# An order of its own for each engine in a chunked recurrence, in place of a common grid of 32 slots

## The chip, the cores and the metric

The program runs on all 8 cores of one Trainium2 chip. Each core runs the same instructions on its own 512 tokens and on what lies ahead of them; the cores do not talk to each other. The metric is the device time of the slowest core, in microseconds. A core has a matrix engine (TensorE, PE in the rows), VectorE (DVE), ScalarE (ACT), GpSimd (POOL) and the queue of SyncE (SP). Each engine takes its instructions strictly in the order of its own stream, and waits for the others through counting semaphores.

## The reference, cut to what matters

A block of two parts. The second (six windowed attention layers, each with a gated feed-forward) is not touched by the change. The first holds a recurrence over 2048 tokens and 8 heads with 64 keys and 64 values:

```
mem   = 0.9 * mem + drive_t;  spike = mem > 0.5;  mem = mem - 0.5 * spike
alpha = sigmoid(a_t + asp * spike)        # 1 where a head has no spike
beta  = sigmoid(b_t + sum(spike * bsp))   # 0 where a head has no spike
s     = s * alpha
s     = s + (beta * k_t) x (v_t - k_t . s)
out_t = q_t . s
```

Around it stand a short convolution, the projections to q, k, v, drive, alpha and beta, norms of q and k, a norm per head and an output projection with a gate.

## The kernel before

`recurrence` works on the tokens in 16 groups of 128 (`NG = 16`), feature dimension on the 128 partitions. A group is 8 pairs of chunks of 8 tokens. Its work has five parts, each a Python function per engine that takes a group `g` and a slot `u`, and issues what that engine does there:

- `fronts(g)`: projections k, v, q and the drive of the next group, their squares and norms; on ScalarE also `read_drive` and `seed`, which start the threshold bounds.
- `compare(g)`, `follow(g)` (VectorE alone): the spikes. 32 links a group, each a compare against 15 thresholds and then a scan, one after the other because each reads what the one before wrote. `pair_bounds`, `triple_bounds` and `thresholds` build the thresholds; `spikes` makes the spikes from the kept resets.
- `elements(g)`: alpha and beta, their logarithms (`al`, `be`), the running sums `ex` on VectorE, the four exponentials on ScalarE (`ea`, `eb`, `gm`, `p8`, semaphore `exps`), and on GpSimd the products `ka`, `kb`, `kab`, `kd`, `kcb`, and `qa`, `qc` for groups with an output.
- `matrices(g)`: per chunk pair a small triangular matrix is inverted by powers: `mt`, `mm`, `m2`, `p1`, `v1`, `tt`, then the corner and `wx` (W by head), all as 32x32 products with TensorE, and copies and masks between; `vbr`, `kcr`, `kdx` are transposed rows of v, k and k-decay, each copied out of PSUM by ScalarE in four quarters (`by_half`).
- `state(g)`: 8 steps. TensorE: u from `tt`, `wx` and the state; VectorE: `ux` (L1304); TensorE: the state product (L749); VectorE: the sum that makes the new state (L1310). GpSimd makes the decayed state that this sum adds (L553, rc_state_decayed). `output(g)` for the last 6 groups: products with q, head norm, transposes, projection.

What follows what is fixed by `periods`: a common grid. In period `p` the engines work at `state(p)`, `matrices(p+1)`, `elements(p+2)`, `compare/follow/fronts(p+3)` and `output(p-1)`, and every engine goes through the same 32 slots:

```
for p in range(-3, NG + 1):
    for u in range(2 * STEPS):
        state(p, u); compare(p + 3, u); matrices(p + 1, u); follow(p + 3, u)
        elements(p + 2, u); fronts(p + 3, u); output(p - 1, u)
```

(shortened: each call has a guard on its group). State step t has slots 4t to 4t+3: u at 4t, `ux` at 4t+1, product at 4t+2, sum at 4t+3. The alpha copy is `elements` slot 12 of ScalarE, the gate slot 11, beta's sigmoid slot 10, the `kdx` quarters slot 11 of `matrices`. PSUM has eight banks; CHAIN, KB, MAT0 and MAT1 are each used by many products in turn within a period. Before the periods, between about 53 and 83 us, stands the output gate's own small computation.

## Time and profile before

| | |
|---|---|
| median of 3 runs | 1717.41 us (1715.32 to 1718.33) |
| profiled execution | 1721.26 us |
| span of its slowest core (core 4) | 1719.5 us |
| spans of all cores | 1699.0 to 1719.5 us |
| mean granted TensorE clock per core | 0.795 to 0.813 of full speed |
| share of the span: TensorE, VectorE, ScalarE, GpSimd | 75%, 74%, 51%, 40% |
| chain that ended last | PE 23%, DVE 11%, issue 4%, ACT 4% |

A row of the waits names who waited, for whom, how long in total, how often, and the longest. A row of the timeline has the start, the time to the end of the (merged) instructions, the engine and the line. The granted clock is 1.00 at 2.4 GHz and 0.50 at 1.2 GHz. A busy TensorE is one with matmuls under way, not one at its peak.

### The profile page before, as it was taken

How to read it: one execution, taken by the hardware profiler on the slowest of the kernel's cores; microseconds unless marked ns; L12 is line 12 of the kernel's file. 1: busy time of each engine (PE TensorE's matmuls, PEld its weight loads, DVE VectorE, ACT ScalarE, POOL GpSimd, SP SyncE). 2: the span in 40 equal slices, each digit the busy share in tenths (PEclk: the TensorE clock that was granted, in tenths of full speed). 3: DMA queues.
4: the chain of work that ended last, by engine and by line, in shares of the span. 5: the costliest groups of instructions: out<-in, count | busy, mean ns of one | idle time of the engine just before them, and what ended most of it. 6: DMA issues, size and time to landing. Idle time of an engine off the chain costs nothing. (4 is left out here: it accounts for less than half of the span.)

```text
span 1719.5 us, 53922 instructions; the slowest of 8 cores (1699.0 to 1719.5 us)
## 1 busy us (share of the span) xinstructions
PE 1295.6 (75%) x22822; PEld 944.2 (55%) x22822; DVE 1274.7 (74%) x3092; ACT 877.9 (51%) x1774; POOL 689.0 (40%) x678
## 2 busy tenths in 40 slices
PE   3235777778877887888875478888878888888885
PEld 1124555556655666666642156565556565566664
DVE  5487877777778887773223599999789999998861
ACT  4234544444445555554212256666656666666552
POOL 0324555555555565566100243344334333333320
PEclk9566677776778688888656589999999999988775
DMA  1200000000000000000001300031020030120000
GB/s 48 55 1 2 3 3 3 3 3 2 3 3 3 3 4 3 4 3 4 3 21 45 92 22 26 26 90 38 26 90 26 26 91 26 33 84 26 14 26 19
DMA packets 23361, 43.15 MB, mean 25 GB/s; under 512 B 4849, under 2 KB 15537, under 8 KB 22354
## 3 DMA queue, kind: packets, MB, share of 16 engines
q1 hardware_dynamic: 23122, 39.71, 7.9%
q8 instruction: 181, 2.97, 0.7%
q14 instruction: 58, 0.48, 0.1%
HBM read 22.27 MB, written 0.26 MB: 13 GB/s over the span
## 5 line engine op out<-in xcount | busy, mean ns | idle before, releaser
L1707 PE MATMUL ps<-layer_wqkv,xs 128*128 128x512 f32 x392 | 201.8, 641 | 21.9 <-POOL xs L1666 12.2
L1291 DVE TENSOR_TENSOR_SCAN ps<-small_consts,ps 128x64 f32<-128x64 f32 x512 | 149.6, 292 | 22.0 <-DVE rc_resets L1239 0.5
L553 POOL TENSOR_TENSOR rc_state_decayed<-rc_state,rc_p 128x256 f32<-128x256 f32 x128 | 81.8, 639 | 135.1 <-DVE rc_state L1310 134.1
L1757 PE MATMUL ps<-kt,qt 128*64 128x64 f32 x2048 | 88.2, 251 | 57.9 <-ACT kt L1879 57.9
L1691 POOL TENSOR_TENSOR pr<-pr,rs 128x1024 f32<-128x1024 f32 x32 | 60.8, 1901 | 151.6 <-DVE rs L2033 151.6
L1272 DVE TENSOR_TENSOR ps<-rc_thresholds,ps 128x60 f32<-128x60 f32 x512 | 112.3, 219 | 11.9 <-DVE ps L1291 0.5
L1757 PEld LDWEIGHTS ps<-kt,qt 128*64 128x64 f32 x2048 | 79.7, 162 | 74.0 <-issue 74.0
L1664 POOL COPY xs<-xa 64x160 f32<-64x160 f32 x33 | 10.3, 311 | 267.0 <-PE ps L1707 197.5
L1707 PEld LDWEIGHTS ps<-layer_wqkv,xs 128*128 128x128 f32 x392 | 72.1, 202 | 81.5 <-issue 79.1
L1901 ACT ACTIVATE pt<-ps 64x512 f32<-64x512 f32 x128 | 75.7, 591 | 67.6 <-PE ps L1769 65.6
L1310 DVE TENSOR_TENSOR rc_state<-rc_state_decayed,ps 128x256 f32<-128x256 f32 x128 | 53.3, 416 | 68.9 <-PE ps L749 66.7
L706 PE MATMUL ps<-conv_out,rc_w 128*128 128x128 f32 x304 | 77.6, 420 | 25.2 <-ACT rc_k_raw L1104 18.6
L749 PE MATMUL ps<-rc_ux,rc_kd_rows 32*64 32x128 f32 x1024 | 73.2, 366 | 30.3 <-DVE rc_ux L1304 30.1
L1853 ACT ACTIVATE squares<-ps 128x1024 f32<-128x1024 f32 x65 | 66.4, 1021 | 51.7 <-PE ps L1707 51.6
L1304 DVE TENSOR_TENSOR rc_ux<-ps,small_consts 128x128 f32<-128x128 f32 x128 | 36.4, 284 | 72.0 <-PE ps L740 71.9
L706 PE MATMUL ps<-leaky_conv,rc_w 128*128 128x128 f32 x128 | 35.7, 435 | 64.5 <-ACT rc_al L1141 37.2
L1685 POOL TENSOR_TENSOR kr<-kr,k_parts 128x1024 f32<-128x1024 f32 x33 | 77.7, 2355 | 16.1 <-DVE k_parts L1968 13.8
L1681 POOL TENSOR_TENSOR qr<-qr,q_parts 128x1024 f32<-128x1024 f32 x32 | 77.1, 2409 | 17.6 <-DVE q_parts L1968 17.6
L706 PEld LDWEIGHTS ps<-conv_out,rc_w 128*128 128x128 f32 x304 | 63.7, 303 | 35.2 <-ACT rc_k_raw L1104 24.8
L2008 DVE TENSOR_REDUCE rn<-squares 128x16 f32<-128x1024 f32 x65 | 78.5, 1207 | 0.0
L1867 ACT ACTIVATE qt<-ps 64x1024 f32<-64x1024 f32 x64 | 65.2, 1018 | 24.9 <-PE ps L1732 24.1
L728 PE MATMUL ps<-rc_vbr,rc_tt 32*32 32x64 f32 x1024 | 47.8, 264 | 37.8 <-DVE rc_state L1310 36.0
(320 smaller groups left out, 3733.8 us busy)
## 6 DMA issues: line engine op xcount, KB each, us to landing
vs<-vs SPq DMA_DIRECT2D x33, 384.0 KB, 3.5
layer_wqkv<-in_wqkv SPq DMA_DIRECT2D x6, 1536.0 KB, 9.2
vs<-vs SPq DMA_DIRECT2D x32, 128.0 KB, 3.4
layer_wo_pairs<-in_wo SPq DMA_DIRECT2D x6, 512.0 KB, 9.4
layer_w<-in_w SPq DMA_DIRECT2D x6, 341.0 KB, 8.2
layer_w<-in_w SPq DMA_DIRECT2D x6, 192.0 KB, 6.9
x_stream<-in_x SPq DMA_DIRECT2D x4, 256.0 KB, 7.2
gate_wff<-in_L_attn_Wff SPq DMA_DIRECT2D x3, 256.0 KB, 4.3
```

The lines of the kernel that those rows point to most:

```text
L553: return pool.tensor_tensor(out, x, y, ALU.mult)
L706: ins = pe.matmul(slot(bank(bank_n), m), weights[:, P * m:P * m + P], x, start=True, stop=True)
L749: ins = pe.matmul(ps[HALF[k // 2], DS + k % 2, 0:2 * DK], kdx[QUAD[k], par, t, :], ux[QUAD[k]].rearrange("p m v -> p (m v)"), start=True, ...
L1272: dve.tensor_tensor(at_link(k)[:, :, :, 1:], of_block, at_link(k)[:, :, :, 0:1].broadcast_to([P, 2, 2, NTH]), ALU.is_gt).then_inc(q["above ...
L1291: dve.tensor_tensor_scan(links[:, to:to + SCAN], s.ratios, links[:, link(k):link(k) + SCAN], 0.0, ALU.mult, ALU.add).then_inc(q["resets"], 1)
L1681: pool.tensor_tensor(qr[:], qr[:], t2[:], ALU.add).then_inc(q["q_added"], 1)
L1685: pool.tensor_tensor(kr[:], kr[:], t3[:], ALU.add).then_inc(q["k_added"], 1)
L1707: ins = pe.matmul(ps[:, bank0 + m, :], xs[:, j % 2, HALO:HALO + TILE], wqkv[:, l % 2, col + 512 * m:col + 512 * m + 512], start=True, stop ...
L1757: ins = pe.matmul(ps[HALF[k], S0 + f, 64 * m:64 * m + 64], qt[:, m, n, :], kt[:, m, WIN * n:WIN * n + 2 * WIN], start=True, stop=True)
L1853: act.activation(sq[:, k, :], two(QK0), ACT.Square).then_inc(q[("q_squared", "k_squared")[k]], 1)
L1901: act.activation(pt[HALF[f], 4 * h:4 * h + 4, :, f, :].rearrange("p m n i -> p (m n) i"), ps[HALF[f], O0 + h, :].rearrange("p (n i) -> p n ...
L2008: own(dve.tensor_reduce(dst, heads(sq[:, k, :]), AX_X, ALU.add))
```

## The change

`periods` goes. Each engine gets a list of calls of its own, run for each `p` from `FIRST_PERIOD` to `LAST_PERIOD`; `run` skips a call whose group does not exist. The instructions of a period stay the same. Some calls are split, so that their pieces can stand apart: `by_half` into its quarters (`matrices` 40 to 51 on ScalarE), the threshold functions into `future(g, 0..11)`, the exponent sums into eight pieces (`elements` 17 to 20 and 34 to 38 of VectorE), `kd`'s chunk scaling (33), `qa` (33), the mask of `bx` (33), the products of `bt` (33, 34). Calls that relied on an earlier one in the common order now wait by themselves (`ka_ready`, `kb_ready` are new semaphores, and some thirty waits on old ones are added).

```
+        FIRST_PERIOD, LAST_PERIOD = -6, NG + 3
+
+        def run(part, g, u):
+
+            if 0 <= g < NG:
+                part(g, u)
...
                     elif u == 24:
+                        pool.wait_ge(q["ka_ready"], g + 1)
+                        pool.wait_ge(q["gated"], 2 * g + 1)
+                        if g >= 1:
+                            pool.wait_ge(q["mt_mm"], g)
                         times(kab[:], ka[:], be[:]).then_inc(q["kab_ready"], 1)
...
+                elif 40 <= u < 44:
...
+                        by_half(vbr[:, g % 2], q["vrow_in"], u - 40, -1.0)
...
+                    elif u in (35, 36):
+                        k = u - 34
+                        own(dve.tensor_tensor(exr[:, :, 4 + k], exr[:, :, 3 + k], alr[:, :, 4 + k], ALU.add))
```

GpSimd's list in full, one call per line in the change, here run together:

```
elements(p,23) state(p-2,24) elements(p,22) elements(p,25) elements(p,24) state(p-2,28)
elements(p,33) elements(p,26) elements(p,28) elements(p,27) state(p-1,0) matrices(p,5)
elements(p+1,2) elements(p+1,3) state(p-1,4) matrices(p,6) matrices(p,33) elements(p+1,9)
state(p-1,8) elements(p+1,13) state(p-1,12) elements(p+1,12) elements(p+1,16)
elements(p+1,15) state(p-1,16) matrices(p,7) elements(p+1,4) state(p-1,20)
```

ScalarE's, from its second step of the state on (g = p - 1 for the state):

```
state(p-1,2) fronts(p+2,1) output(p-2,3) elements(p+1,4) elements(p+1,8) output(p-2,7)
state(p-1,6) matrices(p,40) (41) (42) (43) elements(p+1,11) elements(p+1,12) matrices(p,7)
elements(p+1,10) output(p-2,14) state(p-1,10) matrices(p,44) output(p-2,17)
elements(p+1,15) state(p-1,14) matrices(p,45); and in the next round first
fronts(p+1,15), matrices(p-1,46) (47) ... (13) ... (48) (49) (50) (51)
```

TensorE's, first half:

```
matrices(p-1,23) elements(p+1,2) state(p-2,30) output(p-2,0) matrices(p,0) state(p-1,0)
output(p-2,1) matrices(p,1) (2) state(p-1,2) matrices(p,3) elements(p+1,4) (5) (6) (7)
state(p-1,4) matrices(p,4) elements(p+1,8) (9) (10) state(p-1,6) elements(p+1,11)
matrices(p,5) (6) state(p-1,8) output(p-2,12) fronts(p+2,13) output(p-2,13) state(p-1,10)
```

In its second half the k projection (`fronts` 23, 24), v's (26, 27) and the sums of squares (28, 29) stand close together, between `state` 18 and 24, with `matrices` 14, 15, 33, 34 among them.

VectorE's list has 132 calls. Round about the state steps 2 and 3, and from the last exponent sum to the last state sum:

```
state(p,9) follow(p+3,10) compare(p+3,11) follow(p+3,11) state(p,11) compare(p+3,12)
follow(p+3,12) later(p+3,11) compare(p+3,13) follow(p+3,13) compare(p+3,14) state(p,13)
matrices(p+1,10) follow(p+3,14) compare(p+3,15) state(p,15)
...
elements(p+2,38) spikes(p+3,1) compare(p+3,21) later(p+4,3) follow(p+3,21) spikes(p+3,2)
later(p+4,4) compare(p+3,22) state(p,23) follow(p+3,22) matrices(p+1,16) compare(p+3,23)
later(p+4,5) state(p,25) matrices(p+1,17) follow(p+3,23) matrices(p+1,14) compare(p+3,24)
follow(p+3,24) state(p,27) compare(p+3,25) follow(p+3,25) matrices(p+1,22) compare(p+3,26)
next round: follow(p+2,26) state(p-1,29) compare(p+2,27) follow(p+2,27) compare(p+2,28)
follow(p+2,28) compare(p+2,29) follow(p+2,29) elements(p+2,3) compare(p+2,30) state(p-1,31)
```

`later` is `future` without the six pieces of group 0 that stand ahead of the loop. A `spikes` piece has two instructions, a `follow` with number 3 modulo 4 also a copy.

## Rows read from the trace of the kernel before

**Rows 1.** Windows by stage: time, busy (instructions) per engine, TensorE clock, DMA.
```profile
86.00:141.85 55.85, 20.18 (x200) 16.81 (x200) 47.14 (x187) 19.66 (x49) 17.18 (x14) 0.63 0.00 1
141.85:538.49 396.64, 304.42 (x7873) 231.69 (x7874) 307.38 (x1183) 184.72 (x479) 210.24 (x218) 0.72 0.01 3
538.49:818.23 279.74, 235.06 (x6868) 180.84 (x6872) 197.87 (x712) 150.29 (x387) 167.80 (x173) 0.81 0.01 4
818.23:892.00 73.77, 59.77 (x1592) 43.20 (x1589) 20.18 (x49) 16.61 (x49) 11.71 (x19) 0.59 0.01 3
```

**Rows 2.** Timeline of VectorE (start, us): first and tenth of 16 rc_mt.
```profile
141.85 0.43 DVE L1314 COPY_PREDICATED rc_mt<-small_consts,ps 128x256 f32<-128x256 uint32 x1
...
538.49 0.44 DVE L1314 COPY_PREDICATED rc_mt<-small_consts,ps 128x256 f32<-128x256 uint32 x1
```

**Rows 3.** Waits of VectorE, 226.16 to 538.49: total us, times, longest.
```profile
DVE rc_state L1310 <- PE ps L749: 31.5, 16, 4.1
DVE rc_ux L1304 <- PE ps L740: 15.1, 15, 1.4
DVE rc_tt L1344 <- PE ps L689: 6.2, 7, 0.9
```

**Rows 4.** Waits of TensorE, the same stretch.
```profile
PE ps L706 <- ACT rc_al L1141: 20.7, 7, 3.1
```

**Rows 5.** Windows cut from one plain period, columns as in rows 1.
```profile
360.31:376.90 16.59, 12.32 (x354) 9.17 (x354) 13.68 (x51) 10.09 (x26) 7.63 (x10) 0.99 0.01 3
376.90:400.40 23.50, 19.29 (x411) 14.75 (x412) 17.57 (x68) 7.28 (x21) 15.62 (x15) 0.50 0.01 2
400.40:404.60 4.20, 2.92 (x134) 1.93 (x133) 3.19 (x15) 2.98 (x7) 0.61 (x1) 1.00 0.02 4
...
390.40:400.40 10.00, 9.95 (x139) 7.94 (x140) 7.93 (x26) 2.79 (x8) 8.06 (x8) 0.50 0.01 2
```

**Rows 6.** Timeline of TensorE: the same state product at either clock.
```profile
365.68 0.45 PE L749 MATMUL ps<-rc_ux,rc_kd_rows 32*64 32x128 f32 x8 [0.30 <-DVE rc_ux L1304]
...
378.38 0.70 PE L749 MATMUL ps<-rc_ux,rc_kd_rows 32*64 32x128 f32 x8
```

**Rows 7.** Timeline, 388.9 to 397: from ex ready to rc_kd.
```profile
388.96 0.28 DVE L1384 TENSOR_TENSOR rc_p<-rc_lg,rc_ex 128x64 f32<-128x64 f32 x1
...
390.47 0.24 ACT L1150 ACTIVATE rc_p<-rc_p 128x64 f32<-128x64 f32 x1
...
390.79 1.40 POOL L553 TENSOR_TENSOR rc_ka<-rc_kn,rc_ea 128x512 f32<-128x512 f32 x1 [3.45 <-ACT rc_p L1150]
...
392.27 1.27 POOL L553 TENSOR_TENSOR rc_kb<-rc_kn,rc_eb 128x512 f32<-128x512 f32 x1
...
393.61 0.87 POOL L553 TENSOR_TENSOR rc_state_decayed<-rc_state,rc_p 128x256 f32<-128x256 f32 x1
...
394.45 1.64 POOL L553 TENSOR_TENSOR rc_kab<-rc_ka,rc_be 128x512 f32<-128x512 f32 x1
...
396.05 1.15 POOL L553 TENSOR_TENSOR rc_kd<-rc_kb,rc_ea 128x512 f32<-128x512 f32 x1
```

**Rows 8.** Groups of VectorE in plain periods (busy, mean ns), and min/median/max overall.
```profile
L1232 DVE TENSOR_TENSOR rc_thresholds<-rc_bounds_of,rc_thresholds 128x448 f32<-128x448 f32 x18 | 18.2, 1012 | 0.0
...
L1214 DVE TENSOR_TENSOR rc_bounds_of<-rc_bounds,rc_bounds_of 128x64 f32<-128x64 f32 x18 | 9.3, 519 | 0.0
...
L1232 DVE TENSOR_TENSOR rc_thresholds<-rc_bounds_of,rc_thresholds x32: 607/608/1524, 60.9 to 737.3; 128x448 f32<-128x448 f32 x32
...
L1214 DVE TENSOR_TENSOR rc_bounds_of<-rc_bounds,rc_bounds_of x32: 231/249/1201, 59.7 to 731.3; 128x64 f32<-128x64 f32 x32
```

**Rows 9.** Timeline of VectorE, last state steps of the tail.
```profile
882.61 0.42 DVE L1310 TENSOR_TENSOR rc_state<-rc_state_decayed,ps 128x256 f32<-128x256 f32 x1 [0.90 <-PE ps L749]
884.60 0.29 DVE L1304 TENSOR_TENSOR rc_ux<-ps,small_consts 128x128 f32<-128x128 f32 x1 [1.57 <-PE ps L740]
885.79 0.42 DVE L1310 TENSOR_TENSOR rc_state<-rc_state_decayed,ps 128x256 f32<-128x256 f32 x1 [0.90 <-PE ps L749]
```

More of the change, by code:

```diff
@@ L680, in _ @@
                 gate_parts()
-                periods(state, matrices, elements, idle, idle)
+                for p in range(FIRST_PERIOD, LAST_PERIOD):
+                    run(elements, p, 23)
+                    run(state, p - 2, 24)
+                    run(elements, p, 22)
+                    run(elements, p, 25)
+                    run(elements, p, 24)
+                    run(state, p - 2, 28)
+                    run(elements, p, 33)
+                    run(elements, p, 26)
+                    run(elements, p, 28)
+                    run(elements, p, 27)
+                    run(state, p - 1, 0)
+                    run(matrices, p, 5)
+                    run(elements, p + 1, 2)
+                    run(elements, p + 1, 3)
+                    run(state, p - 1, 4)
+                    run(matrices, p, 6)
+                    run(matrices, p, 33)
+                    run(elements, p + 1, 9)
+                    run(state, p - 1, 8)
+                    run(elements, p + 1, 13)
+                    run(state, p - 1, 12)
+                    run(elements, p + 1, 12)
+                    run(elements, p + 1, 16)
+                    run(elements, p + 1, 15)
+                    run(state, p - 1, 16)
+                    run(matrices, p, 7)
+                    run(elements, p + 1, 4)
+                    run(state, p - 1, 20)
             @block.tensor
@@ L1152, in output @@
                 def output(g, u):
+                    if not gives(g):
+                        return
                     if u == 3:
@@ new lines, in future @@
+                    if part == 0:
+                        out, values, first, of_last = t3[:, :, 1 + least], bound(g, b, 3), t3[:, :, 0], "paired"
+                    elif part == 1:
+                        dve.wait_ge(q["paired"], 2 * v + 2)
+                        out, values, of_last = t2[:, :, 1 + 3 * least:4 + 3 * least], t3[:], "tripled"
+                        first = t2[:, :, 0:1].broadcast_to([P, HQ, 3])
+                    else:
+                        dve.wait_ge(q["tripled"], 2 * v + 2)
+                        out, values, of_last = th[:, b, :, 1 + 7 * least:8 + 7 * least], t2[:], "thresholds"
+                        first = th[:, b, :, 0:1].broadcast_to([P, HQ, 7])
@@ L1236, in keep_resets @@
+                    if least:
+                        dve.scalar_tensor_tensor(out=out, in0=values, scalar=-GROW[3 - part], in1=first,
+                                                 op0=ALU.add, op1=ALU.min).then_inc(q[of_last], 1)
+                    else:
+                        dve.tensor_tensor(out, values, first, ALU.max).then_inc(q[of_last], 1)
                 def keep_resets(v, k, piece):
@@ L1387, in output @@
                 def output(g, u):
+                    if not gives(g):
+                        return
                     if u == 2:
```

463 lines of the change are left out of this document (353 added, 110 removed).

## The prediction

> **What bounds the kernel now.** I began with the stretches, to see where the change can act at all [rows 1]. All it touches lies between 53 and 892 us, and the lists proper begin to matter at about 86. The stretch from 141.85 to 538.49 is nine plain periods of the recurrence, 44.1 us each; from 538.49 to 818.23 there are six that also have the output's work, 46.6 us each; the rest is a fill of 55.9 us and a tail of 73.8 us. The period marks are the masked copy that makes rc_mt, once per group [rows 2]. The reader is to see that in a plain period no engine is full: VectorE 307.4 of 396.6 us (77%), TensorE 304.4 (77%) at a mean granted clock of 0.72, GpSimd 53%, ScalarE 47%. In the six later ones TensorE has 84%, VectorE 71%.
>
> Then the waits over seven plain periods (312.3 us, 44.6 each). VectorE stands 31.5 + 15.1 + 6.2 = 52.8 us, 7.5 us a period, and always for TensorE: for the state product, for u, for the last power [rows 3]. TensorE's longest named wait is that for rc_al, 20.7 us in seven times, 3.0 each [rows 4]. So each waits for the other, which is what a common slot order gives: an instruction of one engine that is late holds everything behind it in the same slot sequence.
>
> Last I cut one period by the clock [rows 5]. Full speed (2.4 GHz) up to 376.9, then half (1.2 GHz) for 23.5 us, from the wait for rc_al on, then full again. Of TensorE's 34.5 us of work, 19.3 are done at half speed. The same eight state products take 0.45 us in one and 0.70 in the other, a factor of 1.56 [rows 6]; all at full speed the work would be 12.3 + 2.9 + 19.3/1.56 = 27.6 us, all at half speed 15.2 x 1.56 + 19.3 = 43.1 us.
>
> **The change, part by part.** No arithmetic and no transfer is added or removed. The same instructions stand in four lists, the pieces are finer (a threshold bound, one copied quarter, one step of the exponent sums), and more of them carry a wait of their own.
>
> *VectorE.* If it never waited for TensorE its period would be 44.6 - 7.5 = 37.1 us, with today's durations and small gaps [rows 2, 3]. That is the floor I build on. What of the 7.5 us comes back? In the new list I count the instructions between a u and its state sum, for steps 0 to 7: 10, 6, 4, 3, 9, 19, 5, 9; and between a sum and the next u: 16, 6, 6, 6, 6, 4, 5, 7. An instruction has 37.1 / 131 = 0.28 us (1183 in nine periods, 131 each [rows 1]). TensorE and the handover need 1.2 us from u to sum and 2.0 from sum to u, at half clock and with the output's products [rows 9]. So four stretches are short at half clock: u to sum of steps 2 and 3 (1.1 and 0.85 against 1.2), sum to u of steps 5 and 6 (1.1 and 1.4 against 2.0), some 2.0 us together; divided by 1.56, the needs are 0.8 and 1.3 and only 0.2 us is missing. Between the two, and with something for unevenness, I leave 1.4 us of waits a period: 38.5 us. From below the waits can't go under 0, from above none may go away.
>
> *ScalarE and rc_al.* Before, the beta sigmoid and the four kd_rows quarters come ahead of the two gate instructions and the al copy. In the new list the gate and al (elements 11, 12) follow the vbr quarters and come ahead of both. TensorE has two squarings and a u step to do between alpha's last product and the drive. So I take its 3.0 us wait to under 1 us; behind it now stands all of TensorE's queue, the state products among it. This is also where the clock fell [rows 4, 5].
>
> *GpSimd.* Its list puts kb ahead of the decay of step 6, and ka, kd, kab ahead of that of step 7. All four need the exponentials. From the rows [rows 7]: ScalarE's last exponential is issued some 1.5 us after VectorE's ex is ready, then kb 1.27, decay 0.87, ka 1.40, kd 1.15, kab 1.64, decay 0.87. In sum 8.7 us from ex ready to the last decay. VectorE's list has 20 instructions from there to the sum of step 6 and 15 more to that of step 7, 35 x 0.28 = 9.9 us. That work hides the chain, with 1.2 us to spare, so no cost in my sum; if that cover is gone, each microsecond here is one per period, 15 in all. Late next would be the first u of the next group.
>
> *The added waits.* Some thirty a period on all engines, nearly all on events long past. The trace doesn't show the price of a met wait. From below it is 0, from above I take 0.1 us each for VectorE's eight, 0.8 us a period, 12 us in all. I take 0, since they stand in gaps that VectorE's dependent pairs leave anyway.
>
> *Contention.* VectorE's threshold maximum takes 0.61 us alone and up to 1.52; the mean in plain periods is 1.01, that of the first bound 0.52 against a median of 0.25 over the whole stage [rows 8]. Two of each a period: 0.81 + 0.54 = 1.4 us lost to something beside them. With a shorter period GpSimd's share goes from 53% to 61%, and this loss to about 1.6: +0.2 us, in the noise of my 1.4. If none of the four met it: -1.4; if all four were at their maxima, 1.52 and 1.20: +1.4. The Trainium skill ("GPSIMD Engine Reference", section 1, Specifications) says that GpSimd shares SBUF interfaces with VectorE and contends with VectorE instructions that read two SBUF inputs. The trace agrees in kind, as both instructions read SBUF alone. By the rule the finer spreading of these bounds over a busier GpSimd would cost and not give; by the row's mean, scaled, it is 0.2 us a period, 3 us in all, against none.
>
> *The output periods.* TensorE's work is 235.1 / 6 = 39.2 us at a clock of 0.81 and it is idle 7.4 us a period [rows 1]. VectorE's 33.0 us is less, so TensorE is the bound, and small waits count there. I leave it 3.4 us of idle time (somewhat under half of today's): 42.6 us. Below: 39.2 with none. Above: 46.6.
>
> *Fill and tail.* In the fill VectorE is busy 47.1 of 55.9 us; of the 8.7 us I give back 4. The tail ends in a bare chain of eight state steps, two sums 3.2 us apart at half clock [rows 9], which no order shortens; I give 1 us.
>
> *The sum.* Nine plain periods: 9 x (44.1 - 38.5) = 50. Six output periods: 6 x (46.6 - 42.6) = 24. Ends: 5. Together 79 us. The profiled execution took 1721.3 us with a span of 1719.5, 3.9 us over the median of 1717.4; against itself it would come to 1642, and from the median 1717.4 - 79 = 1638 us, 4.6% less.
>
> **The rivals.**
> *The clock never rises (slower).* In the period shown TensorE did corner products and projections nearly without a gap before it rose, 9.95 of 10 us busy [rows 5]. An order that mixes small products and short waits into that may leave it low. Plain periods would then have 43.1 + 1.4 = 44.5 us. For the output periods, mean clock 0.81 means that 38% of the time, some 14.9 us of work, is already at half speed; the rest would go from 24.3 to 37.9, so 52.8 + 3.4 = 56.2 us. That is 9 x 0.4 + 6 x 9.6 - 5 = +56 us: 1773. It decides from a mean clock of about 0.60 on: there, between the two ends, plain periods have some 40 to 41 us and output ones 51 to 52, so that -31 and +31 cancel. For it: the tail has a mean clock of 0.59 with TensorE busy 81% [rows 1]. Against it: the tail has few of the large products, and each period keeps its block of projections together. The Trainium skill ("TensorE: Matmul & The Clock Gate", "A second HAM failure mode: psum-queue depth-cycling") tells of a kernel in which short idle moments between groups of products made the clock swing. By that rule this change, which trades one long wait for short ones, wins nothing in the clock; whether it does is open in the trace. Chance 0.09.
> *Small gain.* The lists fit the durations of a plan, and not those of the chip: each list waits at its head with ready work behind it. Half of the gain goes: 1717 - 25 - 10 - 3 = 1680 (1665 to 1712). For it: nothing reorders at run time, and the GpSimd chain has only 1.2 us of cover to spare. Chance 0.22.
> *No change.* The events that gate a period (bank reuse, exponentials, thresholds) set 44 us whatever the order: 1717. Against it: no engine is over 77%, and the longest single wait is one of placement. Chance 0.04.
> *Large gain.* The clock stays high, TensorE's work falls toward 27.6 us, VectorE has only its 37.1 and less contention: 9 x 8.1 + 6 x 7.4 + 7 = 124: 1593. Chance 0.12.
> The forecast, 1638, has 0.53.
>
> **How the numbers follow.** Likeliest 1638. Its bounds: 35.7 to 40.5 us for plain, 41 to 44.5 for output periods, so 1617 to 1668. To leave out no more than 2 in 10 the range goes up into the small gain and down to the large one: 1595 to 1692. What a measurement of this kernel can tell from no change is about 0.2% (3.4 us). Faster: 0.53 + 0.21 + 0.12 = 0.86. Within 0.2%: 0.04, with a rest of the small gain 0.05. Slower: 0.09, from the clock.
>
> **What would show it.** In the profile after: rc_mt marks 38 to 39 us apart in groups 0 to 9 and 42 to 43 after; VectorE's share over 85% in plain periods; its wait at L1310 for the state product under 1.5 us a period; TensorE's wait for rc_al under 1 us; mean clock in plain periods 0.72 or more. I am wrong if the marks stay above 42 (then look for a list that waits for one event each period, GpSimd's decays of steps 6 and 7 first), or if the clock is under 0.6. I would be too careful if the marks are near 36.

## The result, and the profile after

The changed kernel takes 1589.2 us (median of 4, 1587.8 to 1591.0) beside 1717.9 for the kernel before in the same rounds: a ratio of 0.923 (0.918 to 0.929), 7.7% less. In two later batches it took 1591.8 (ratio 0.930, 0.926 to 0.934) and 1589.5 (0.927, 0.925 to 0.930), so the gain is 7.0 to 7.7%. In some executions a kernel runs some per cent slower, with a lower granted clock on one die or both; such slow runs are left out of every time and ratio here and below. The forecast was 1638 us with a range down to 1595, so the direction was right and the time lies 6 us below the range.

The profiled execution took 1589.84 us, its slowest core (core 0) has a span of 1588.0, and the cores' mean granted clocks are 0.839 to 0.850 (before: 0.795 to 0.813).

The page's busy line, core 0, all of the span:

```profile
PE 1225.5 (77%) x22822; PEld 904.1 (57%) x22822; DVE 1256.9 (79%) x3092; ACT 874.0 (55%) x1774; POOL 697.0 (44%) x678
```

The windows by stage, with the columns of [rows 1], to which they answer one by one (fill, nine plain periods, six with output, tail):

```profile
86.00:140.32 54.32, 21.80 (x211) 18.86 (x212) 48.20 (x199) 19.87 (x52) 20.14 (x17) 0.58 0.00 1
140.32:466.85 326.53, 277.93 (x7937) 217.36 (x7935) 294.66 (x1185) 185.76 (x485) 216.46 (x219) 0.80 0.01 4
466.85:708.71 241.86, 211.38 (x6935) 166.39 (x6933) 190.67 (x704) 145.70 (x379) 166.00 (x170) 0.87 0.02 4
708.71:770.00 61.29, 51.76 (x1441) 37.83 (x1441) 17.05 (x45) 15.09 (x46) 12.44 (x19) 0.64 0.01 3
```

Plain periods went from 44.1 to 36.3 us, output periods from 46.6 to 40.3 on this core, and VectorE is now busy 90% of a plain period (77% before). Two rows need a second look. VectorE's own busy time in the nine plain periods fell from 307.4 to 294.7 us with the same instructions, 34.15 to 32.74 us each, and TensorE's in the six output periods from 235.1 to 211.4 (39.2 to 35.2 each), at a clock of 0.87 in place of 0.81.

The timeline of VectorE, first, tenth and last of the 16 period marks, as in [rows 2]:

```profile
140.32 0.44 DVE L1470 COPY_PREDICATED rc_mt<-small_consts,ps 128x256 f32<-128x256 uint32 x1
...
466.85 0.43 DVE L1470 COPY_PREDICATED rc_mt<-small_consts,ps 128x256 f32<-128x256 uint32 x1
...
708.71 0.43 DVE L1470 COPY_PREDICATED rc_mt<-small_consts,ps 128x256 f32<-128x256 uint32 x1
```

The waits over seven plain periods (210.94 to 466.85, 255.9 us), which answer to [rows 3] and [rows 4] (total us, times, longest):

```profile
POOL rc_kb L538 <- ACT rc_p L1274: 28.7, 7, 4.2
...
PE ps L780 <- DVE rc_ux L1460: 15.2, 15, 2.2
...
PE ps L759 <- DVE rc_state L1466: 7.5, 12, 1.3
...
DVE rc_au L1520 <- PE ps L945: 2.2, 5, 1.0
...
DVE rc_ux L1460 <- PE ps L771: 1.6, 3, 0.9
...
DVE rc_tt L1513 <- PE ps L720: 1.0, 1, 1.0
...
DVE rc_state L1466 <- PE ps L780: 0.7, 3, 0.3
```

VectorE's waits for TensorE are 5.5 us in seven periods, 0.8 a period, where they were 7.5. TensorE's matmuls have no wait for rc_al left (3.0 us a period before). They wait for VectorE, for ux and the state, 22.7 us in seven periods, 3.2 each, where it was 39.0, 5.6 each, as the waits of the kernel before over the stretch of [rows 4] show:

```profile
PE ps L728 <- DVE rc_state L1310: 20.5, 21, 2.2
...
PE ps L749 <- DVE rc_ux L1304: 18.5, 23, 1.7
```

The waits fell on both sides, and VectorE's are all but gone.

The stages on all cores make the fair table, since the slowest core was core 4 before and core 0 after. Means over the eight cores, us, from each core's rc_mt marks and from the start of the stage that follows the recurrence:

| | first mark | plain period | output period | tail | next stage starts |
|---|---|---|---|---|---|
| before | 141.5 | 44.28 | 46.77 | 76.7 | 897.3 |
| after | 139.3 | 36.20 | 39.74 | 67.6 | 771.1 |
| gain | 2.2 | 9 x 8.1 = 73 | 6 x 7.0 = 42 | 9.1 | 126 |
| forecast | 4 | 50 | 24 | 1 | 79 |

Behind that the attention stages take 809.0 and 808.5 us: nothing was lost or won there.

### The profile page after: what moved, and what is told of

Same layout as the page of the kernel before. It is cut to its first block and busy times, and to the rows that moved or that the text cites. A ratio compares the mean times of both kernels' runs of the same rounds, so it can differ in the third digit from the quotient of the medians.

```text
span 1588.0 us, 54268 instructions; the slowest of 8 cores (1575.2 to 1588.0 us)
## 1 busy us (share of the span) xinstructions
PE 1225.5 (77%) x22822; PEld 904.1 (57%) x22822; DVE 1256.9 (79%) x3092; ACT 874.0 (55%) x1774; POOL 697.0 (44%) x678
## 5 line engine op out<-in xcount | busy, mean ns | idle before, releaser
L2004 PE MATMUL ps<-layer_wqkv,xs 128*128 128x512 f32 x392 | 194.9, 621 | 21.7 <-POOL xs L1963 12.0
L538 POOL TENSOR_TENSOR rc_state_decayed<-rc_state,rc_p 128x256 f32<-128x256 f32 x128 | 91.4, 714 | 94.8 <-DVE rc_state L1466 93.5
L780 PE MATMUL ps<-rc_ux,rc_kd_rows 32*64 32x128 f32 x1024 | 67.9, 336 | 28.7 <-DVE rc_ux L1460 26.3
L2079 PEld LDWEIGHTS ps<-pt,vs 128*64 128x64 f32 x2048 | 63.9, 141 | 18.4 <-ACT pt L2198 14.5
L2079 PE MATMUL ps<-pt,vs 128*64 128x64 f32 x2048 | 68.3, 226 | 2.1 <-ACT pt L2198 2.1
L1460 DVE TENSOR_TENSOR rc_ux<-ps,small_consts 128x128 f32<-128x128 f32 x128 | 36.4, 285 | 40.9 <-PE ps L771 40.5
L2089 PEld LDWEIGHTS ps<-ot,layer_wo_pairs 128*128 128x128 f32 x512 | 63.3, 196 | 9.4 <-issue 7.7
L737 PE MATMUL ps<-conv_out,rc_w 128*128 128x128 f32 x304 | 57.7, 336 | 12.7 <-ACT rc_k_raw L1216 12.5
```

Of the source, the lines that this page charges most:

```text
L538: return pool.tensor_tensor(out, x, y, ALU.mult)
L2004: ins = pe.matmul(ps[:, bank0 + m, :], xs[:, j % 2, HALO:HALO + TILE], wqkv[:, l % 2, col + 512 * m:col + 512 * m + 512], start=True, stop ...
L2079: ins = pe.matmul(ps[HALF[e], O0 + k, 64 * m:64 * m + 64], vs[:, j % 2, 1 - k, DH * (2 * m + e):DH * (2 * m + e) + DH], pt[:, m, 2 * k + e ...
L2089: ins = pe.matmul(ps[:, O0, 0:TILE], wo[:, PLACE[j][0] % 2, m, :], ot[:, m, :], start=(m == 0), stop=(m == PAIRS - 1))
```

## The experiments

Unless said otherwise, each kernel is the changed one with one edit, its ratio is to the kernel before on the same chip, and period lengths are means over all cores. The changed kernel's own plain and output periods were 36.2 to 36.4 and 39.7 to 39.9 us in its three batches.

**1. All pieces and all waits of the new kernel, but the 32 slots (old_order_new_pieces).**

```
-                for p in range(FIRST_PERIOD, LAST_PERIOD):
-                    run(matrices, p - 1, 23)
...
+                for p in range(-3, NG + 1):
+                    for u in range(2 * STEPS):
+                        run(state, p, u)
...
```

> The new calls with all their waits and splits, but run in the old 32 slots on every engine. If the order makes the gain: 1717 us within 6, so the period marks stay near 44 and 46.6 us. If the finer pieces and the waits at each piece make it: a good part of the 128 us is here, under 1680. If the added waits cost what I put as their upper bound: up to 1729.

Measured: 1729.1 us, ratio 1.0087 (1.0062 to 1.0111). Plain periods 45.08, output periods 47.31. So the order makes all of the gain. The waits and splits together cost 15 us, 0.8 us a plain period: what I had as the upper bound of a cost that I then took at 0. They weren't separated from each other. In the new order that price is part of a sum that is still 128 us smaller.

**2. GpSimd alone back in the slots (gpsimd_old_order).** The other three lists order their pieces in ways that a common grid contradicts, so that with one or two of those put back two engines wait for each other in a circle. How the gain divides among these three wasn't tried.

```
-                    run(elements, p + 1, 13)
-                    run(state, p - 1, 12)
-                    run(elements, p + 1, 12)
...
+                        run(state, p, u)
+                        run(matrices, p + 1, u)
...
+                        run(elements, p + 2, u)
```

> The new kernel, with GpSimd alone back in the 32 slots (the only one of the four lists that can go back alone; with another one the streams would wait for each other in a circle). GpSimd is busy some 65% in a plain period. If the place of its long products sets what VectorE loses beside them and how late the decays come: VectorE's busy time rises by 1 to 2 us a period and its waits return, in all +15 to +45 us over the new kernel's 1589. If the other three lists alone make the gain: within 5 us of 1589.

Measured: 1655.3, ratio 0.966 (0.964 to 0.969); plain 39.87, output 44.60. GpSimd's list is worth some 66 us, more than the 15 to 45 I expected. The other half of that expectation went the other way: VectorE's busy time fell to 31.4 us a plain period (mean of the cores), where the new kernel has 32.7 and the kernel before 34.3. So VectorE's lighter work does not come from GpSimd's list, and by itself it doesn't make the short period. What came back is waits. Those of 226 to 450 us, five to six plain periods of this kernel:

```profile
PE ps L760 <- DVE rc_ux L1440: 36.2, 12, 5.6
...
DVE rc_ex L1515 <- POOL rc_al L538: 27.0, 6, 4.5
```

rc_al is late by 4.5 us each time, VectorE stands at its next instruction that reads it, and TensorE stands behind VectorE. In the slots GpSimd does the beta gate's product (slot 12) ahead of alpha's (13), where the new list has 13 ahead of 12; but its wait for beta from ScalarE is only 4.3 us in five times, so this exchange is at most a part of the 4.5, and the rest wasn't traced.

**3. The kernel before, with rc_al's copy earlier on ScalarE (al_copy_early).** This tests my reading that TensorE's 3.0 us wait [rows 4] is one of placement.

```
-                    elif u == 10:
+                    elif u == 12:
                         act.wait_ge(q["be_ready"], g + 1)
...
-                    elif u == 12:
+                    elif u == 11:
                         act.wait_ge(q["alpha_mm"], g + 1)
```

> The kernel before with ScalarE's gate and al copy moved ahead of the beta sigmoid and of the kd_rows quarters, nothing else. The 3.0 us wait for rc_al a period should fall to about 1. If placement of this one step held the periods and the clock: 1 to 3 us a period less, 1675 to 1700, and a granted clock in plain periods over 0.76. If the wait is only one of many and another takes its place: 1710 to 1720, clock as before (0.72).

Measured: 1723.4, ratio 1.0057 (1.0036 to 1.0078), some 10 us more; plain 44.71. The waits, 226 to 450, five plain periods:

```profile
POOL rc_be L553 <- ACT rc_be L1132: 23.7, 5, 4.8
...
DVE rc_tt L1344 <- PE ps L689: 16.5, 5, 3.5
...
PE ps L689 <- ACT rc_v L1075: 12.7, 5, 2.5
```

The wait for rc_al is gone, as said, and three others have come: beta's sigmoid is now late for GpSimd, the copy of v1, which stands behind the quarters on ScalarE, for TensorE, and the last power for VectorE, 3.3 us each time where it had 0.9 [rows 3]. Moving the step on one engine only passes the wait on. And the granted clock of the plain periods stayed at 0.71 in the mean of the cores, as before: the wait for rc_al, at which the prediction saw the clock fall, is not what holds it low.

**4. The kernel before, with four moves that fit together (grid_moves).** ScalarE: gate in slot 10, rc_al copy 11, kd_rows 12, beta's sigmoid 13. GpSimd: beta's product from 12 to 14, so that alpha's is ahead.

```
-                    elif u == 12:
+                    elif u == 14:
...
+                        pool.wait_ge(q["gate_ready"], g + 1)
                         times(al[:], al[:], gate[:]).then_inc(q["gated"], 1)
```

> The kernel before, in its common slots, with the early al copy and also what then stood in its way: GpSimd's al products ahead of beta's gate product, the kd_rows quarters behind the gate, beta's sigmoid behind the v1 copy. If the gain of the new lists is in a few such places: periods 2 to 4 us shorter, 1650 to 1690. If each place freed only shows the next (slots keep the four engines in step): 1705 to 1725.

Measured: 1684.0, ratio 0.983 (0.980 to 0.986); plain 42.05, output 45.30. Four coordinated moves within the common slots give 29 us, a quarter of the whole; the same idea with ScalarE alone lost 10. VectorE's busy time didn't fall here (34.8 us a plain period, 34.3 before), so this quarter is won from waits alone.

**5. More work on VectorE (vector_more).** Eight copies of 64 columns a group, ahead of compares, meant to add 1.1 to 1.6 us a period.

```
+                    if n % 4 == 1:
+                        dve.tensor_copy(extra[:], s.ident[:, 0:64])
```

> The new kernel plus one small SBUF copy on VectorE (128x64, some 0.13 to 0.2 us, nobody reads it) in 8 of the 32 links of a group: 1.1 to 1.6 us a period. If VectorE sets the plain periods and TensorE the output ones: plain +1.1 to 1.6, output ones +0 to 0.8, in all +12 to +20 us. If something else sets the plain periods (the GpSimd chain, ScalarE): under +5 us. If VectorE sets all of them: +17 to +24.

Measured: 1618.2, ratio 0.944 (0.942 to 0.946), beside 0.930 for the changed kernel: some 25 us more. Plain periods grew by 1.1 us and output periods by 2.2. But the copies took far longer than I had meant:

```profile
L1440 DVE COPY rc_extra<-small_consts 128x64 f32<-128x64 f32 x72 | 33.5, 465 | 1.3
```

VectorE's busy time rose by 2.0 us a plain period and by 2.4 an output one (means of the cores; part of each copy overlaps its neighbours, and the sign change became shorter). So about half of the added work came through in a plain period, and nearly all in an output period.

**6. More work on TensorE (tensor_more).** Two of the products that count spikes are done twice, 1.0 us a period.

```
+                        sums(KB, spk, u - 8)
                         ins = sums(KB, spk, u - 8)
```

> The new kernel with the two matmuls that count a head's spikes issued twice each (some 1.0 us more of TensorE a period at full clock, same result). If TensorE sets the output periods only: output +0.8 to 1.2 a period, plain under +0.4, in all +5 to +10 us. If the clock rises with more work and gives it back: under +3. If TensorE sets the plain ones as well: +14 or more.

Measured: 1600.5, ratio 0.934 (0.931 to 0.938), some 7 us more. Plain periods took 0.1 us more, output periods 1.7. The repeated products take 0.9 us at full clock, and TensorE's busy time as a whole rose by 0.5 us a plain and 1.3 an output period. In a plain period at most a fifth of TensorE's added work came through, where it was half of VectorE's. So VectorE is the nearer of the two to setting the plain period, and the pair of experiments shows no more than that.

**7. Less work on VectorE (vector_less).** Leaves out the wide part of four threshold bounds.

```
+                    if g and part == 2:
+                        out, values, first = out[:, :, 0:1], values[:, :, 0:1], first[:, :, 0:1]
```

> The new kernel with the four 448-wide threshold instructions of a group cut to 64 wide from group 1 on (it leaves out seven eighths of the thresholds' last level), 1.5 us less VectorE work a period. If VectorE sets the plain periods: -1.2 to -1.6 us each, and if it has a part in the output ones too (vector_more added 2.3 us to these): -0.5 to -1.5 there, 15 to 24 us less in all. If a chain through GpSimd or ScalarE stands close behind: under 8 us less.

Measured: 1585.9, ratio 0.925 (0.922 to 0.928). VectorE has 1.0 us less work in a plain period (31.65 beside 32.67 in the mean of the cores), but the period is only 0.3 us shorter (35.91 beside 36.24). The wait that came, over nine plain periods:

```profile
DVE rc_ex L1537 <- POOL rc_al L538: 4.5, 9, 1.6
...
DVE rc_ux L1462 <- PE ps L771: 4.3, 11, 0.8
```

These waits were 1.5 and 1.8 us in the changed kernel's nine periods. Right behind VectorE stand the chain through GpSimd's rc_al and the state chain.

**8. Less work on TensorE in output periods (tensor_less).** Leaves out three of the eight pairs of output-projection products, 1.0 us.

```
+                            if k % 2 and k < H - 1:
+                                continue
```

> The new kernel without three of the eight matmul pairs of the output projection (it leaves out three heads' share of the output), 1.0 us less TensorE work at full clock in each output period. If TensorE's work sets these periods: -1.0 to -1.8 us each, 6 to 11 us less in all, plain ones as before. If they are set by the handovers between TensorE and VectorE: -0 to -0.4 us each, within 3 us.

Measured: 1590.6, ratio 0.929 (0.926 to 0.932); output periods 39.84, no change. TensorE's busy time fell by only 0.3 us a period, so this is a weak pull; it gives no sign that TensorE's amount of work sets these periods, although more of it in another place (experiment 6) cost 1.7.

**9. The threshold bounds side by side again (bounds_together).** The new VectorE list puts the maximum and the minimum of a bound apart; here they stand in a row as in the kernel before.

```
-                    run(later, p + 4, 0)
                     run(elements, p + 2, 35)
...
+                    run(later, p + 4, 0)
                     run(later, p + 4, 1)
```

> The new kernel with each pair of threshold-bound instructions back side by side on VectorE's list (four of twelve calls moved), all else as in the new one. If the splitting is what brought VectorE's contention down (threshold maximum 1.01 to 0.62 us): that mean goes back over 0.8 and the time rises by 10 to 25 us. If the place against GpSimd's products did it, and the split only filled VectorE's dependent pairs: +0 to +6 us, so 1589 to 1595.

Measured: 1594.8, ratio 0.933 (0.929 to 0.938). The groups of VectorE in its plain periods (busy, mean ns):

```profile
L1397 DVE SCALAR_TENSOR_TENSOR rc_thresholds<-rc_bounds_of,rc_thresholds 128x448 f32<-128x448 f32 x18 | 16.5, 914 | 0.0
...
L1400 DVE TENSOR_TENSOR rc_thresholds<-rc_bounds_of,rc_thresholds 128x448 f32<-128x448 f32 x18 | 12.2, 676 | 0.0
```

The minimum is back at 914 ns (669 in the new list, 856 in the old), the maximum stays near its 620, and VectorE's busy time is 0.6 us a period higher. Plain periods took 0.1 to 0.3 us more, and the next stage starts 3 to 8 us later on the mean core than in the three batches of the changed kernel. The intervals of the ratios touch (0.926 to 0.934 in one of them), so this is a small cost, as the second of the two expectations had it, and no more.

**10. The sign change with two inputs (minus_by_two_inputs) and away from GpSimd's product (vb_later).** The first instruction of the exponent sums takes 1.2 us in the new order and took 0.22 before. One edit changes its form, the other moves the product of v and beta (`elements` 15) on GpSimd behind a state decay.

```
-                        own(dve.tensor_scalar(exr[:, :, 2], alr[:, :, 3], -1.0, None, ALU.mult))
+                        own(dve.tensor_tensor(exr[:, :, 2], zero[:], alr[:, :, 3], ALU.subtract))
```

```
-                    run(elements, p + 1, 15)
                     run(state, p - 1, 16)
+                    run(elements, p + 1, 15)
```

> The new kernel, with the sign change of the exponents (VectorE, 1.19 us in the mean there, 0.22 before) made as zero minus x, an instruction with two SBUF inputs, and not as a product with a constant. If the form with one input and one constant is what is held up while GpSimd runs vb: it takes 0.25 to 0.3 us, 0.9 us a period, and VectorE-bound plain periods fall by it: -8 to -14 us. If any instruction there is held up: no change, within 3 us of the new kernel.

> The new kernel with GpSimd's vb product and the decay of step 4 exchanged, so that the shorter one (0.61 us instead of 1.27) runs beside VectorE's sign change, which now takes 1.19 us. If VectorE's instruction on SBUF is held up for as long as the GpSimd one that starts with it: sign change 0.6 to 0.7 us, plain periods 0.4 to 0.6 us shorter, 5 to 9 us less. If it is not tied to that: within 3 us of the new kernel.

Measured: 1591.1, ratio 0.9285 (0.926 to 0.931), and 1592.9, ratio 0.931 (0.929 to 0.933), neither apart from the changed kernel. The sign change by two inputs:

```profile
L1537 DVE TENSOR_TENSOR rc_ex<-rc_zero,rc_al 128x64 f32<-128x64 f32 x9 | 11.1, 1229 | 1.8 <-POOL rc_al L539 1.5
```

and with the product moved, beside the copy that follows it:

```profile
L1540 DVE COPY rc_ex<-rc_al 128x64 f32<-128x64 f32 x9 | 6.9, 772 | 0.0
...
L1535 DVE TENSOR_SCALAR rc_ex<-rc_al 128x64 f32<-128x64 f32 x9 | 5.6, 619 | 1.7 <-POOL rc_al L538 1.5
```

The form makes no difference. The move halves the sign change and takes the copy from 217 to 772 ns: together 1.39 us in place of 1.40. Neither is a gain.

**11. Both copies on ScalarE (ex_on_scalar).** The sign change and the copy leave VectorE.

```
+                    elif u == 40:
...
+                        act.activation(rows(ex[:])[:, :, 2], rows(al[:])[:, :, 3], ACT.Copy, scale=-1.0).then_inc(q["ex_seeded"], 1)
+                        act.activation(rows(ex[:])[:, :, 4], rows(al[:])[:, :, 4], ACT.Copy).then_inc(q["ex_seeded"], 1)
```

> The new kernel with the two copies that begin the exponent sums (sign change, 1.19 us in the mean beside GpSimd, and a copy, 0.22) made by ScalarE, which is busy 55% of a plain period, behind its kcr quarters. If VectorE sets the periods and a loss beside GpSimd can be had back by moving the instruction to another engine: plain periods 0.8 to 1.3 us shorter, 10 to 20 us less, about 1575. If the loss only goes to VectorE's next instruction on SBUF, as it did when vb was moved: within 4 us of the new kernel.

Measured: 1583.4, ratio 0.9236 (0.920 to 0.927), beside 0.9273 (0.925 to 0.930) for the changed kernel in the same batch. Plain periods 35.25, one us less; output periods 40.10, 0.2 more; the next stage starts 8 us earlier on the mean core. Of the two kernels it is probably the better, by some 6 us, but the intervals touch. VectorE's busy time fell by 1.0 us a plain period and the period by all of that, where the same relief by leaving work out (experiment 7) gave 0.3: these two copies also stand in the chain from rc_al to the exponentials, and which of the two counted isn't separated.

**12. TensorE kept busy in the kernel before (before_kept_warm).** Four products without use, ahead of the wait for rc_al.

```
+                            for k in range(4):
+                                pe.matmul(ps[:, DS, 256:512], s.ones_block, w4[:, 0, 0:256], start=True, stop=True)
```

> The kernel before, with four useless 256-column matmuls (2.5 us at full clock) issued where TensorE waits 3.0 us for rc_al, ahead of that wait. If the clock fell for that wait and the low clock held the periods: mean clock in plain periods from 0.72 to over 0.85, periods 1 to 4 us shorter, 1650 to 1700. If order and not clock held them: clock up, periods within 0.5 us of 44.3, so 1710 to 1725. If the clock falls at another place all the same: clock under 0.78 and nothing shorter.

Measured: 1709.2, ratio 0.9985 (0.9965 to 1.0006). Windows of its core 4, plain and output periods, columns as in [rows 1]:

```profile
142.00:534.00 392.00, 302.49 (x7978) 229.97 (x7978) 308.97 (x1189) 184.97 (x482) 210.31 (x218) 0.79 0.01 3
534.00:814.00 280.00, 238.81 (x6894) 185.90 (x6898) 193.61 (x708) 148.76 (x385) 166.84 (x173) 0.83 0.01 4
```

The added products take 2.0 us a period at full clock. The granted clock went from 0.72 to 0.79 in plain periods, nearly the 0.80 of the new kernel, and the period from 44.28 to 43.56, a little past the 0.5 us that I had allowed for order alone. So a clock raised this far is worth some 0.7 us of the 8.1, and the order the rest.

**13. TensorE kept busy in the tail (tail_kept_warm).** Sixteen products without use between the last eight state steps, with two waits ahead of them for the bank that they write.

```
+                        if g == NG - 1:
+                            pe.matmul(ps[:, LINKS, 0:256], s.ones_block, w4[:, 0, 0:256], start=True, stop=True)
```

> The new kernel with one useless 256-column matmul behind every u product and every state product of the last group (16 in all, 0.63 us each at full clock, into a bank that nobody reads any more). The last eight state steps run at half clock, 3.2 to 4.3 us apart. If the clock is what makes the tail long: it is at full for most of the last group, steps come to 2.2 to 2.8 us, the tail loses 6 to 12 us and the kernel 6 to 12. If the chain of handovers sets the steps whatever the clock: the added work delays them, tail +0 to +8 us.

Measured: 1593.2, ratio 0.931 (0.929 to 0.933). The last state sums of this kernel, in VectorE's timeline:

```profile
759.93 0.42 DVE L1473 TENSOR_TENSOR rc_state<-rc_state_decayed,ps 128x256 f32<-128x256 f32 x1 [0.79 <-PE ps L785]
...
762.45 0.42 DVE L1473 TENSOR_TENSOR rc_state<-rc_state_decayed,ps 128x256 f32<-128x256 f32 x1 [0.78 <-PE ps L785]
```

and of the changed kernel:

```profile
760.96 0.42 DVE L1466 TENSOR_TENSOR rc_state<-rc_state_decayed,ps 128x256 f32<-128x256 f32 x1 [0.90 <-PE ps L780]
...
764.13 0.42 DVE L1466 TENSOR_TENSOR rc_state<-rc_state_decayed,ps 128x256 f32<-128x256 f32 x1 [0.90 <-PE ps L780]
```

A bare step is 2.5 us in place of 3.2, as expected. But on other cores of the changed kernel it is 2.4 with no help at all, as on core 0 in the third batch, where the clock of the tail was 0.81 by itself (0.63 on the core shown). The last seven steps took 20.9 us with the extra products on every core. Without them they took 17.6 to 25.4, mean 21.0, on the eight cores of the changed kernel (21.2 and 22.7 in the other two batches). Cores that had 25.4 gained and cores that had 17.6 lost: the mean tail is 68.2 us beside 67.6 to 69.0, no net gain.

**14. The changed kernel again (new_again, new_third).** No edit; it is what the others of their batch are held against.

> The new kernel once more, on the chip of the three runs beside it: 1585 to 1593.

> The new kernel, beside the three below on the same chip: 1587 to 1597.

Measured: 1591.8 and 1589.5, ratios 0.930 and 0.927, as told at the start.

## Why the forecast was right in direction and too small in size

The forecast gained 79 us and the kernel 128. In the stages, some 23 us of the difference lie in the plain periods, 18 in the output periods and 8 in the tail. The prediction's own sign that it was too careful, marks near 36 us apart, is what came.

**VectorE's waits for TensorE come back: right, and a little more.** I left 1.4 of 7.5 us a period, 0.8 stayed.

**"With today's durations", the floor of 37.1 us: this is the step that failed.** I held VectorE's own work constant, and expected 0.2 us more from contention. It fell by 1.41 us. The groups of VectorE in the nine plain periods, after:

```profile
L1420 DVE TENSOR_TENSOR rc_spk<-rc_resets,rc_bounds 128x64 f32<-128x64 f32 x72 | 18.4, 272 | 0.3
...
L1426 DVE SCALAR_TENSOR_TENSOR rc_resets<-rc_spk,rc_resets 128x64 f32<-128x64 f32 x54 | 14.5, 268 | 1.9
L1397 DVE SCALAR_TENSOR_TENSOR rc_thresholds<-rc_bounds_of,rc_thresholds 128x448 f32<-128x448 f32 x18 | 12.0, 669 | 0.0
...
L1400 DVE TENSOR_TENSOR rc_thresholds<-rc_bounds_of,rc_thresholds 128x448 f32<-128x448 f32 x18 | 11.2, 620 | 0.0
L1535 DVE TENSOR_SCALAR rc_ex<-rc_al 128x64 f32<-128x64 f32 x9 | 10.7, 1185 | 1.6 <-POOL rc_al L538 1.5
...
L1529 DVE TENSOR_TENSOR rc_aus<-rc_au,rc_aux 64x128 f32<-64x128 f32 x9 | 6.5, 723 | 0.0
...
L1400 DVE TENSOR_TENSOR rc_bounds_of<-rc_bounds,rc_bounds_of 128x64 f32<-128x64 f32 x18 | 4.2, 231 | 0.3
```

and of the kernel before, those that [rows 8] doesn't have:

```profile
L1252 DVE TENSOR_TENSOR rc_spk<-rc_resets,rc_bounds 128x64 f32<-128x64 f32 x72 | 23.6, 328 | 0.0
...
L1258 DVE SCALAR_TENSOR_TENSOR rc_resets<-rc_spk,rc_resets 128x64 f32<-128x64 f32 x54 | 17.2, 318 | 1.8
...
L1233 DVE SCALAR_TENSOR_TENSOR rc_thresholds<-rc_bounds_of,rc_thresholds 128x448 f32<-128x448 f32 x18 | 15.4, 856 | 0.0
...
L1367 DVE TENSOR_TENSOR rc_aus<-rc_au,rc_aux 64x128 f32<-64x128 f32 x9 | 2.5, 275 | 0.0
...
L1376 DVE TENSOR_SCALAR rc_ex<-rc_al 128x64 f32<-128x64 f32 x9 | 1.9, 216 | 0.0
```

The six kinds of threshold bounds, two instructions each, took 7.54 us a period before and 5.72 after; the threshold maximum is at 620 ns where it was 1012, the first bound at 231 where it was 519. The spikes and what removes them gained 0.75 us, rc_aux 0.30. That is 2.9 us less. Against it the sign change lost 0.97 us and rc_aus 0.45. The sum, -1.45, is the measured -1.41. For the two maxima and the two first bounds alone my own bound from below was -1.4, and they gave 1.36. (The bound from above was miscounted: with all four at 1.52 and 1.20 us they would cost 2.4 us more than their means, not 1.4.) The row said how much was lost to something beside them, and I kept the loss although the order of just these instructions was what changed. The Trainium skill ("GPSIMD Engine Reference", section 1, Specifications) names GpSimd's sharing of SBUF with VectorE: as a reason for the loss that agrees with the rows of experiment 10, but from it I drew that a busier GpSimd costs more, and the measurement says otherwise: GpSimd's share of the plain periods rose from 53% to 66% while VectorE's work fell.

What counts is which of the two starts first. The same maximum on VectorE, beside the product rc_kb on GpSimd, in the kernel before (where [rows 7] have that product, 392.27 us, 1.27 long) and in the changed one:

```profile
392.50 1.52 DVE L1232 TENSOR_TENSOR rc_thresholds<-rc_bounds_of,rc_thresholds 128x448 f32<-128x448 f32 x1
```

```profile
342.59 0.62 DVE L1400 TENSOR_TENSOR rc_thresholds<-rc_bounds_of,rc_thresholds 128x448 f32<-128x448 f32 x1
```

```profile
342.76 1.59 POOL L538 TENSOR_TENSOR rc_kb<-rc_kn,rc_eb 128x512 f32<-128x512 f32 x1 [4.08 <-ACT rc_p L1274]
```

Before, VectorE started 0.23 us behind GpSimd and took 1.52 us in place of 0.61; in the changed kernel it starts 0.17 us ahead, keeps its 0.62, and the product takes 1.59 in place of 1.27. So the loss has gone over to GpSimd, which is busy 66% of the period where VectorE is busy 90%. It is so on all cores: of the 144 maxima in the plain periods before, 72 had nothing beside them (0.61 us) and 64 started behind rc_kb (1.52 us); after, 136 of 144 start just ahead of a GpSimd instruction, and all take about 0.62. Experiment 2 shows whose order it was: with GpSimd back in its slots the maximum stays at 620 ns. In experiment 4, with both in the slots, it is 1014.

**The plain period.** Forecast 38.5, measured 36.3 on the profiled core. Waits -0.6, VectorE's work -1.4, and -0.5 because I took my base from the seven later periods (44.6) and the sum from all nine (44.1); +0.3 went into small gaps. This is a sum of what VectorE did, and not a proof that each term made the period shorter by its size. When VectorE's work alone was changed, between a quarter and about a half of it came through (2.0 us more cost 1.1, 1.0 less gave 0.3, 0.6 more cost 0.1 to 0.3: experiments 5, 7 and 9), and all of it only where the chain from rc_al was relieved as well (experiment 11). VectorE, at 90%, is the nearest to the bound, with the chain through rc_al and the state chain close behind. (A slip beside it: the lower ends of the prediction's two period ranges, 35.7 and 41, sum to 1603 us and not to 1617.)

**ScalarE and rc_al: half right.** The wait went, as forecast. That it was a matter of placement on ScalarE fell with experiment 3: alone the move costs 10 us, and it gains only with the other moves beside it (experiment 4). Nor did the clock fall for this wait: with it gone the clock stayed as it was (experiment 3).

**GpSimd's cover: held.** No VectorE wait for a decay appears in the waits. GpSimd waits for ScalarE's exponentials instead, 4.1 us a period, as an engine with time to spare.

**The added waits: a missed cost, hidden in a larger miss.** 0.8 us a period, splits included, where the order is kept (experiment 1), forecast 0 with that as the upper bound.

**The output periods: the second term that was mis-sized, 7.0 us in place of 4.0.** The reason was that TensorE is the bound with 39.2 us of work. It has 35.2 now, and idles 5.1 us a period where I left it 3.4. The clock rose from 0.81 to 0.87; by the factor of 1.56 [rows 6] this makes some 2 of the 4.0 us (an estimate), and the rest is open. That its work is the bound has nothing for it in experiment 8, though the pull there was small. VectorE's waits in 504 to 708.7 show the state chain instead:

```profile
DVE rc_ux L1460 <- PE ps L771: 16.2, 15, 3.2
DVE rc_state L1466 <- PE ps L780: 14.0, 13, 2.2
```

That is 5.9 us a period, where the same two waits took 7.6 us in the output periods before. Work added on either engine costs about its length or more here (2.2 us for 2.4 of VectorE's busy time, 1.7 for 1.3 of TensorE's), work taken off gives nothing (1.0 us of VectorE's in experiment 7, 0.3 of TensorE's in experiment 8). I read it as latency along the state chain, where what matters is which instruction stands ahead of u and of the state product. That is argued and not shown; what sets these periods stays open.

**The tail: 9 us in place of 1.** I counted only the bare end of the chain, where a step is still 3.2 us at half clock on the profiled core and 2.4 at best on others (experiment 13). The last seven steps went from 23.9 to 21.0 us in the mean of the cores, 3 of the 9. Ahead of them the steps share TensorE with the rest of the matrices, and the mean granted clock of the tail rose from 0.59 to 0.64; how the gain divides between order and clock wasn't separated. **The fill:** 2 in place of 4.

**The clock never rises: did not happen.** Plain periods rose from 0.72 to 0.80. One of them, cut by the clock as in [rows 5]:

```profile
320.00:323.00 3.00, 3.00 (x35) 2.53 (x34) 2.75 (x12) 0.66 (x3) 3.00 (x4) 0.50 0.01 3
...
327.00:344.00 17.00, 12.80 (x368) 9.08 (x361) 15.78 (x63) 12.35 (x32) 9.93 (x10) 1.00 0.02 4
344.00:357.40 13.40, 12.90 (x423) 10.50 (x420) 11.79 (x52) 3.90 (x12) 9.19 (x12) 0.50 0.01 4
```

It still falls once a period, for some 16 us in place of 23.5. The short waits for ux and state (3.2 us a period) did not hold it down. A plain period is shorter where the clock is higher. On the profiled core the one from 430.87 to 466.85 had a mean clock of 0.97 and took 35.98 us, beside 36.9 to 37.6 for those at 0.77 from the second on. Over all cores, the three batches and the last eight plain periods of each, 63 periods with a clock under 0.78 took 37.6 us in the mean, and 20 with 0.90 or more took 35.3. Which of the two leads the other isn't shown. In the kernel before, extra products alone raised the clock from 0.72 to 0.79 and gave 0.7 of 8 us (experiment 12), so the clock has a part in the gain, and a small one.

The rival nearest to the result was the large gain, 1593 us at a chance of 0.12. Its plain and output periods (8.1 and 7.4 us less) are nearly the measured ones (8.1 and 7.0). Its reason, a clock that stays high, holds only in small part, so that the nearness of its number is in part luck.

## What to carry to other kernels

Where several in-order engines each have a fifth or more of idle time and wait for each other, compute the floor from the busiest engine's own work, and ask of that work too how much of it is stretched by what starts beside it: an order of its own for each engine changes both. Such an order works as a set. One engine's step moved alone lost 0.6%, four matching moves gave 1.7%, all lists 7.0 to 7.7%, and one list taken out of the set lost half of it. Where two engines hold each other up, let the one that is nearer to the bound start first. And test which engine bounds by adding useless work to each, but read from the trace how much was really added: here copies meant as 0.13 to 0.2 us took 0.47, and a rise of 2.0 us in VectorE's busy time cost 1.1 us a period, one of 0.5 us in TensorE's 0.1. Take some away too: it gave less than adding had cost.

## What the runs showed of the hardware

A short VectorE instruction on SBUF alone that starts beside a GpSimd one can last until that one ends, whatever its own length. The timelines of GpSimd and of VectorE in the changed kernel:

```profile
333.45 1.27 POOL L538 TENSOR_TENSOR rc_neg_vb<-rc_v_raw,rc_be 128x512 f32<-128x512 f32 x1
```

```profile
333.24 0.29 DVE L1451 TENSOR_TENSOR_SCAN ps<-small_consts,ps 128x64 f32<-128x64 f32 x1
333.59 1.21 DVE L1535 TENSOR_SCALAR rc_ex<-rc_al 128x64 f32<-128x64 f32 x1
```

The sign change of 64 columns takes 1.21 us and ends at 334.80, just after the product's 334.72; in the kernel before it took 0.216. On all cores, each of the 72 sign changes of the plain periods ends 0.08 to 0.09 us after that product. Beside a decay of 0.61 us it took 0.62, and the copy behind it 0.77 in place of 0.22 (experiment 10). With one input and a constant or with two inputs, it is the same. The other way round, GpSimd's product rc_kb took 1.59 us in place of 1.27 where a threshold maximum had started ahead of it. The compares and scans, which have an operand in PSUM, kept their 220 and 293 ns in both orders. So did eight threshold maxima (0.62 us) that started while GpSimd's one-input bound of beta was under way.

Some thirty more waits a period and the split calls together cost 0.8 us a period when nothing else changed (experiment 1); the price of a wait by itself isn't shown.
